# One product instead of two ahead of the second group, and the centring of a row on DVE, in a recurrent 1024-channel row convolution

**Profiler page.** How to read it: one execution, slowest core, us unless ns; L and a number is a source line. 1 busy time by engine, 2 the same in 40 slices (tenths; PEclk the granted TensorE clock), 3 DMA queues, 4 the chain that set the end, 5 groups by cost and what they waited for, 6 DMA issues and landing times.

```text
span 366.3 us, 27172 instructions; the slowest of 8 cores (362.4 to 366.3 us)
## 1 busy us (share of the span) xinstructions
PE 327.9 (90%) x12196; PEld 321.8 (88%) x12196; DVE 259.1 (71%) x1027; ACT 199.7 (55%) x547; POOL 156.7 (43%) x383
## 2 busy tenths in 40 slices
PE   0024499999999999999999999999999999999996
PEld 0013369999999999999999999999999999999996
DVE  2568886666666666666666677777777777777776
ACT  2049914555655556555565555565555655555552
POOL 2029735545455455554555633332333323333231
PEclk9999999999999999999999999999999999999999
DMA  6999800000000000000000011011110111001101
GB/s 193 327 335 325 303 11 4 2 0 1 0 0 1 2 0 0 0 1 0 2 0 1 0 32 33 22 33 32 33 32 22 32 33 33 32 22 32 32 32 35
DMA packets 10104, 18.60 MB, mean 51 GB/s; under 512 B 1248, under 2 KB 7776, under 8 KB 9696
## 3 DMA queue, kind: packets, MB, share of 16 engines
q1 hardware_dynamic: 9936, 18.35, 15.3%
q10 hardware_dynamic: 144, 0.00, 0.0%
HBM read 13.64 MB, written 4.72 MB: 50 GB/s over the span
## 4 chain that ended last, share of the span: by engine, by line
PE 86%; DMA 8%; SPq 4%; DVE 1%; issue 0%
PE bank L788 84%; DMA far<-x_far 8%; PE bank L765 2%; SPq L314 2%; SPq L308 1%; SPq L311 0%; DVE x L702 0%; DVE total L689 0%; DVE risen L696 0%; DVE bn L631 0%; PE aux L777 0%; PE aux L774 0%; PE aux L781 0%; PE aux L811 0%; DVE moments L611 0%
## 5 line engine op out<-in xcount | busy, mean ns | idle before, releaser
L788 PE MATMUL bank<-parts,w_lo 128*128 128x48 f16 x6016 | 280.9, 183 | 0.0
L788 PE MATMUL bank<-parts,w_hi 128*128 128x48 f16 x6016 | 273.7, 183 | 0.0
L788 PEld LDWEIGHTS bank<-parts,w_hi 128*128 128x128 f16 x6016 | 211.2, 96 | 0.0
L788 PEld LDWEIGHTS bank<-parts,w_lo 128*128 128x128 f16 x6016 | 210.4, 96 | 0.2
L689 DVE TENSOR_REDUCE total<-bank 128x72 f32<-128x144 f32 (+1 forms) x282 | 81.9, 290 | 64.0 <-PE bank L788 55.7
L515 ACT ACTIVATE bank<-seeds,scales 128x432 f32<-128x432 f32 x94 | 57.8, 614 | 14.3 <-POOL scales L364 14.3
L460 POOL TENSOR_SCALAR added<-rows,scales 128x192 f32<-128x192 f32 x47 | 27.6, 587 | 50.4 <-DVEq L727 50.4
L558 ACT ACTIVATE parts<-rows,shifts 128x72 f16<-128x72 f32 (+1 forms) x72 | 25.1, 348 | 32.0 <-DVE rows L696 32.0
L558 ACT ACTIVATE parts<-risen,shifts 128x72 f16<-128x72 f32 (+1 forms) x69 | 24.0, 348 | 31.2 <-DVE risen L696 31.2
L558 ACT ACTIVATE parts<-risen,unscale 128x72 f16<-128x72 f32 (+1 forms) x69 | 24.0, 348 | 28.0 <-DVE risen L696 28.0
L558 ACT ACTIVATE parts<-rows,unscale 128x72 f16<-128x72 f32 (+1 forms) x69 | 24.0, 348 | 27.9 <-DVE rows L696 27.9
(11 more groups left out here) (120 smaller groups left out, 241.6 us busy)
## 6 DMA issues: line engine op xcount, KB each, us to landing
x<-x_own SPq DMA_DIRECT2D x3, 1536.0 KB, 23.0
out<-x SPq DMA_DIRECT2D x48, 96.0 KB, 1.6
w_raw<-w_t SPq DMA_DIRECT2D x8, 512.0 KB, 12.2
far<-x_far SPq DMA_DIRECT2D x7, 576.0 KB, 30.3
far<-x_far SPq DMA_DIRECT2D x3, 192.0 KB, 19.1
bias_sb<-bias ACTq DMA_DIRECT2D x1, 4.0 KB, 5.1
```

Source lines behind the costliest of these rows:

```text
L788: return pe.matmul(acc(t, o), weights(w, o, k), moving(t, k), start=False, stop=(w is w_hi and k == K - 1 and o == BOUNDS[group_of(o) + 1] ...
```

**Old kernel.**

| | before |
|---|---|
| time, median of 3 runs | 367.01 us (366.43 to 367.11) |
| the profiled execution's own time | 368.08 us |
| its span, slowest core | 366.3 us (cores 362.4 to 366.3) |
| PE busy | 327.9 us (90%), 12196 matmuls |
| PEld busy | 321.8 us (88%) |
| DVE busy | 259.1 us (71%) |
| ACT busy | 199.7 us (55%) |
| POOL busy | 156.7 us (43%) |
| chain that ended last | PE 86% (84% of the span on L788), DMA 8%, SPq 4%, DVE 1% |
| granted TensorE clock | full speed in every slice of the span |

**Task.**

```python
def step(carry, x):                      # carry, x: (N, C, W), one row
    new = jax.nn.relu(jnp.einsum('oc,ncw->now', Wm, carry) + bb) + x
    return (new, new)
xs = jnp.moveaxis(gn(x), 2, 0)
_, ys  = jax.lax.scan(step, xs[0], xs[1:])
down   = jnp.concatenate([xs[:1], ys], axis=0)
_, ys2 = jax.lax.scan(step, down[-1], down[:-1], reverse=True)
out    = x + jnp.moveaxis(jnp.concatenate([ys2, down[-1:]], axis=0), 0, 2)
```

**Patch.** Two things change. First, "ahead" holds one product (block 6) instead of two (blocks 6 and 7); the other product (w_lo, input block 0, output block 7) is done with the rest of the third output group, after "ready 1". Second, centring moves from POOL to DVE: DVE centres row 1 beside row 0 before the recurrence, and from then on one row at the end of each downward step, before it opens the window for POOL (`window_open`) on which POOL's scaling of the next row waits.

```diff
@@ POOL
-            def centre(t):
-                h = row_of(t)
-                pool.tensor_tensor(centred[:, h % 2, :, :], x[:, h, :, :], by_channel(mean), ALU.subtract).then_inc(centred_ready, 1)
...
-            centre(0)
             scale_rstd(0)
             normalise(0)
             place_scales(1)
-            centre(1)
             scale_rstd(1)
...
                 if DOWN <= t + 1 < STEPS:
                     rescale(t + 1)
-                if t % 2 == 0 and t + 1 < DOWN:
-                    pool.wait_ge(state_ready, count(t + 1, 0))
-                if t + 1 < DOWN:
-                    centre(t + 1)
@@ DVE
             dve.tensor_tensor(centred[:, 0, :, :], x[:, 0, :, :], by_channel(mean), ALU.subtract).then_inc(centred_ready, 1)
+            dve.tensor_tensor(centred[:, 1, :, :], x[:, 1, :, :], by_channel(mean), ALU.subtract).then_inc(centred_ready, 1)
...
+            def centre(t):
+                h = row_of(t)
+                dve.tensor_tensor(centred[:, h % 2, :, :], x[:, h, :, :], by_channel(mean), ALU.subtract).then_inc(centred_ready, 1)
...
                 low_part(t + 1, 2)
+                if t + 1 < DOWN:
+                    centre(t + 1)
                 if t + 1 >= DOWN:
                     add_row(t + 1)
                 dve.sem_inc(window_open, 1)
@@ TensorE, products() and multiply()
-                            if (w is w_lo and k == 0 and og == GROUPS - 1):
+                            if w is w_lo and k == 0 and o == BOUNDS[GROUPS - 1]:
                                 continue
...
                     elif piece == "ahead":
-                        for o in range(BOUNDS[GROUPS - 1], K):
-                            product(t, w_lo, 0, o)
+                        product(t, w_lo, 0, BOUNDS[GROUPS - 1])
```

**After the run.** The edit cost 1.5% of the run time.

| | before | after |
|---|---|---|
| time, median | 366.91 us (366.43 to 367.11, 4 runs) | 372.1 us (371.88 to 373.26, 4 runs) |
| ratio | | 1.015, 95% interval 1.0126 to 1.0173 |
| the profiled execution's own time | 368.08 us | 371.88 us |
| its span, slowest core | 366.3 us | 370.1 us |

A forecast was written before the change was run, and what follows sets the result against it. The prediction took TensorE's products to bound the recurrence (waits on them for 84% of the span). It summed 367.0 - 1.6 (step starts) + 0.3 (second group's wait) = 365.7 us, range 364.6 to 367.2.

The forecast's parts named there:

- 0.57 us of waiting: DVE's waiting where centring goes; centring costs at most about 0.41 us, POOL's scaling still ends in time; counted as nothing.
- The hole at the step's start: TensorE's 0.05 us gap before a step's later products, read as a wait for the first group's low part; shrinks 25 ns.
- the strongest other side: Hole is TensorE's loop branch: nothing won, second group's lost spare adds some 15 ns each second step; 367.7 us; slower 0.13.
- The forecast gain of 35 ns a pair of steps: At step starts: 25 ns at every second step, about 10 ns at the others; at most 1.6 us over 47 pairs.
- The second group's wait: TensorE reaches the second group's parts 25 ns earlier with only 20 ns spare; part of the gain returns, 0.3 us subtracted.
- a net gain of 1.3 us: Whole kernel: 1.6 us won at the step starts, less 0.3 us for the second group's wait; nothing counted for centring.

**Why the prediction was wrong.**

**The main cause, which the prediction counted as nothing.** The kernel became 5.2 us slower because POOL's scaling of a row now waits for a centring that has only just ended, and DVE's lift of the first group (the add of that row to the group's sum) waits for the scaling; some 4.7 us of the loss is this. The prediction said that centring on DVE fits into 0.57 us of waiting, and that POOL's scaling, which starts later, still ends before it is needed. The first half held: the centring takes 0.35 us, and DVE still waits some 0.30 us after it. The second half failed. Before, POOL centred a row in the step before the one that scales it, 1.4 to 2.6 us ahead of the scaling. In the change DVE centres, at the end of a step, the very row that POOL scales next, and the scaling cannot start before it ends. Centring 0.35 us, 0.23 us until POOL starts, scaling 0.51 us and 0.11 us back to DVE now stand in a row; before, only the scaling did, and it ended 0.27 us ahead of the lift at every second step and 0.56 us ahead at the others. In the change the lift starts 0.21 us later behind its sum at every second step and 0.05 us later at the others. TensorE's first product of the next step then comes 241 ns after the last one instead of 70, and 63 instead of 33. A downward pair of steps went from 6.546 to 6.751 us; 23 pairs of 0.205 us make 4.7 us.

Two runs show that it is this dependence. With the centring on DVE alone, the products in their old order, the kernel took 372.29 us (ratio 1.0131), within the intervals as much as the whole change (1.015). With the centring left on DVE, of the same size and at the same place, but one row further ahead, it took 368.92 us (1.0048), which is what the moved product costs by itself (368.85 us, 1.0041). The rival, that 0.35 us of work on DVE or a later opening of POOL's window is the cost, falls with the second run, where both are as in the change.

The step that failed was a question of which row. The prediction looked at when POOL's scaling starts and at how busy DVE is there; it did not ask which operand the scaling waits for, and how old that operand is when the scaling could start.

**The hole at the step's start.** The prediction took the 0.05 us hole at every second step for a wait for the low part of the first group, the last thing that TensorE needs for a step's first products. As the strongest other side it named the turn of TensorE's loop. It was both. With four steps in the loop the hole stays where no turn comes (60 ns to the first product, 57 ns after the low part's end); with one product ahead and two steps in the loop it stays because of the turn (70 ns). Only with both edits does it shrink, to 32 ns, at the starts without a turn. So the 25 ns that the prediction expected there were the removal of one of two limits that end within some 10 ns of each other, and 3 ns came of them. At the other starts, where it expected about 10 ns, 20 ns came. The forecast gain of 35 ns a pair of steps was thus in part real: with one product ahead alone the starts of an upward pair are 23 ns shorter.

**The second group's wait.** The prediction gave TensorE 20 ns to spare before the first products that need the second group's parts, 25 ns lost by the moved product, and subtracted 0.3 us, some 6 ns a pair. This is the term that was mis-sized: the wait costs 38 ns a pair, and the third group's, which the prediction does not have, another 20 ns. The spare was right, but at every even step TensorE comes not 25 but some 45 ns earlier, since the 20 ns gained at the start come on top; the low part of the second group still ends 925 ns after the last product of the step before, because DVE makes it only after the sum of the third group, which completes with the step's last products. What the start gains is therefore handed back in the same step, and more. Taken together, 23 ns gained and 58 lost, an upward pair went from 6.545 to 6.580 us with one product ahead alone. That kernel took 368.85 us against 367.22, a loss of 0.41% (0.27 to 0.55), where the prediction had a net gain of 1.3 us. In the changed kernel the first group comes so late on the way down that neither later wait binds there, and only the way up pays, 0.64 us.

**What held.** TensorE's products are spaced by 25 ns, the granted clock stayed at full speed in both kernels, and DVE's work alone is not what costs time. Even the strongest rival that the prediction named, 367.7 us, was 4.4 us short, since it left out the centring.

**What to carry to other kernels.**

Before work is moved to an engine with idle time, ask not only whether it fits but how far ahead of its reader it runs: a producer that was a step ahead and now ends right before its reader adds its own length and a release on each side to the chain. If it must move, move it with the same distance, here one row further; that took the centring's loss away without a new buffer, though no kernel with either half of the change was faster than the one before. And a hole in front of a step may have two limits that end together: taking one away shows nothing, so a gain read from a hole should be counted only when the next limit behind it is known.

**What the runs showed of the hardware.**

- A wait of TensorE that binds ends 56 to 58 ns after the end of DVE's instruction in the records, in the median at every such place of these runs. From DVE's centring to POOL's scaling it was 0.23 us, with POOL having several waits to go through. POOL's own work before is not the reason: its instruction ahead of the scaling had ended 0.18 us before at every second step and 2.16 us before at the others, and both kinds have 0.23 to 0.24 us. Why it is so much longer than for TensorE was not tried.
- DVE's centring of 192 columns takes 0.35 us alone and 0.67 us where it starts just behind POOL's scaling; the scaling keeps its 0.51 us. The Trainium skill, "SBUF — State Buffer", section "Who interferes with whom", says that a DVE instruction with two inputs from SBUF contends with a GpSimd instruction that reads SBUF; this trace agrees, with 0.67 against 0.35 us. It goes the other way too: a small POOL instruction (L366) takes 0.34 us where it starts 0.06 us behind the centring, and 0.19 us at the same place of the kernel before.
- The loop's compare and branch on TensorE's queue takes 208 ns in the median (76 to 223), by the records of L833 in the kernel before, of which about 45 ns show as a hole. The Trainium skill, "Advanced Engine Details and Errata", section "Control Flow Timing", gives about 108 ns for such a branch; the trace has 208, and the measurement decides.
- In the first round of TensorE's loop there are pauses of 0.2 to 1.0 us, which the traced cores' views put down to "issue" (counted here where two products start more than 0.28 us apart). The five kernels with two steps in the loop have none or one on a core (16 on 40 cores; six of the eight cores of the kernel before have one, the traced one has none). The two kernels with four steps have one to three on a core (36 on 16 cores); with two products ahead their first eight steps take 1.03 us longer, as much as the kernel lost (368.24 against 367.22 us). Every one of these 52 pauses ends 1.2 to 1.6 us after the end of a 16 KB transfer of the DMA queue that the profile lists as "q8 instruction". That queue makes five transfers on a core with two steps in the loop and seven with four, and none from 75 to 355 us, while the later rounds run. So the pauses go with code that is fetched for the loop's first round; no run changed the fetching alone.
